# One expert phase of 40 blocks in place of two of 24, with the routing steps placed one round earlier

## What was changed

There is one expert phase: after all four batches are routed, one table covers 40 blocks (32 and one for each expert), with one set of padding rows. Routing of batches 0 and 1 starts in round 5 in place of round 6, and a batch's count and place steps stand apart from its choose step, in a later schedule slot. Routing of batch 3 and its scatter come before the first block. The block code is no more written out for every block: TensorE, ScalarE, VectorE and SyncE run turns of 8 blocks in a hardware loop (Fori). TensorE runs 14 products on zeros (WARM_MOE) ahead of its first block. Results are loaded and added for all four batches after the last block. The prefix sum over experts in the table takes three steps in place of seven. The low-rank net has a new order of stages, norm 10 moves from ScalarE to VectorE, and the end steps of layer 1's rounds stand earlier.

```diff
-ROUTE_AT = {(6, 0): [("stats", 0)], (6, 1): [("tile 0", 0), ("tile 1", 0)], (6, 2): [("tile 2", 0)],
-            (6, 3): [("tile 3", 0)], (6, 4): [("transpose", 0)], (6, 5): [("logits", 0)], (6, 6): [("exp", 0), ("choose", 0)],
-            (6, 7): [("stats", 1), ("count", 0), ("place", 0)],
-            (7, 0): [("tile 0", 1)], (7, 1): [("tile 1", 1), ("tile 2", 1)], (7, 2): [("tile 3", 1)], (7, 3): [("transpose", 1)],
-            (7, 4): [("logits", 1)], (7, 5): [("exp", 1), ("choose", 1)], (7, 6): [("count", 1), ("stats", 2)],
-            (7, 7): [("place", 1)]}
-ON_VECTOR = (0, 1, 2, 4, 5, 6, 7, 8, 9)
-WARM_BEFORE = 4
+ROUTE_AT = {(5, 6): [("stats", 0)], (5, 7): [("tile 0", 0), ("tile 1", 0)], (6, 0): [("tile 2", 0), ("tile 3", 0)],
+            (6, 1): [("transpose", 0)], (6, 2): [("logits", 0)], (6, 3): [("exp", 0)],
+            (6, 5): [("stats", 1), ("choose", 0)], (6, 7): [("tile 0", 1), ("tile 1", 1)],
+            (7, 0): [("tile 2", 1), ("tile 3", 1), ("count", 0), ("place", 0)], (7, 1): [("transpose", 1)], (7, 2): [("logits", 1)],
+            (7, 3): [("exp", 1), ("choose", 1)], (7, 5): [("stats", 2), ("count", 1)], (7, 6): [("place", 1)]}
+ON_VECTOR = (0, 1, 2, 4, 5, 6, 7, 8, 9, 10)
+WARM_BEFORE, WARM_MOE = 4, 14
...
-BETWEEN = [("values", 3, 3), ("evac", 3, 1), ("fp", 2), ("hidden", 0), ("nt", 3, 1), ("norm", 3, 1), ("bt", 3), ("fq", 0), ("hidden", 1),
-           ("ot", 3), ("o", 3), ("resid", 3), ("fo", 0), ("stats", 8), ("stats", 7), ("fq", 1), ("hidden", 2), ("apply", 8),
-           ("tr", 4), ("xt", 4), ("q", 4), ("qh", 4), ("ql", 4), ("fo", 1), ("apply", 7), ("ftr", 3), ("fp", 3), ("stats", 9),
-           ("fq", 2), ("hidden", 3), ("apply", 9), ("fo", 2), ("tr", 5), ("xt", 5), ("q", 5), ("qh", 5), *tiles_of(4, range(4)),
-           ("fq", 3), *tiles_of(4, range(4, 8)), ("fo", 3), *tiles_of(4, range(8, 16)), ("exp table",), ("mt", 4), ("mx", 4),
-           ("ql", 5), ("stats", 10), ("apply", 10), ("tr", 6), ("xt", 6), ("v", 1, 3), *tiles_of(5, range(6))]
-
+BETWEEN = [("values", 3, 3), ("evac", 3, 1), ("hidden", 0), ("nt", 3, 1), ("norm", 3, 1), ("ftr", 2), ("bt", 3), ("ot", 3),
+           ("fp", 2), ("hidden", 1), ("fq", 0), ("o", 3), ("resid", 3), ("fo", 0), ("stats", 8), ("stats", 7), ("hidden", 2),
+           ("fq", 1), ("apply", 8), ("tr", 4), ("xt", 4), ("q", 4), ("qh", 4), ("fo", 1), ("apply", 7), ("ql", 4), ("ftr", 3),
+           ("stats", 9), ("fp", 3), ("fq", 2), ("hidden", 3), ("apply", 9), ("fo", 2), ("tr", 5), ("xt", 5), ("q", 5), ("qh", 5),
+           *tiles_of(4, range(4)), ("stats", 10), ("fq", 3), *tiles_of(4, range(4, 8)), ("fo", 3), ("exp table",),
+           *tiles_of(4, range(8, 12)), ("ql", 5), *tiles_of(4, range(12, 16)), ("apply", 10), ("mt", 4), ("mx", 4),
+           ("tr", 6), ("xt", 6), ("v", 1, 3), *tiles_of(5, range(6))]
...
-    return (4, 5, 5) if r % BATCH >= BATCH - 2 else (5, 6, 7)
+    return (4, 5, 5) if r % BATCH >= BATCH - 2 or r > BATCH else (5, 6, 7)
...
-PHASES, RESULTS_AT = 2, 36
-
-
-def blocks(*which):
-    return [("block", n) for n in which]
-
-
-LATE = [("values", LAST, 3), ("evac", LAST, 1), *(("route", "tile %d" % t, B2) for t in range(TILES)),
-        ("nt", LAST, 1), ("norm", LAST, 1), ("bt", LAST), ("ot", LAST), ("table", 0), ("route", "transpose", B2),
-        ("o", LAST), ("resid", LAST), ("route", "stats", B3), ("pads",), ("route", "logits", B2), ("route", "exp", B2),
-        ("route", "choose", B2), ("route", "count", B2), ("warm", 6), ("first rows",), ("route", "place", B2), *blocks(0),
-        *(("route", "tile %d" % t, B3) for t in range(TILES)), *blocks(1), ("route", "transpose", B3), *blocks(2),
-        ("route", "logits", B3), *blocks(3), ("route", "exp", B3), *blocks(4), ("route", "choose", B3), *blocks(5),
-        ("route", "count", B3), *blocks(6), ("route", "place", B3), *blocks(7, 8), ("table", 1), *blocks(*range(9, 40)),
-        ("combine", 0), *blocks(40, 41, 42), ("combine", 1), *blocks(*range(43, 48)), ("last blocks",),
-        ("combine", 2), ("combine", 3)]
+def tiles_routed(b):
+    return [("route", "tile %d" % t, b) for t in range(TILES)]
+
+
+LATE = [("values", LAST, 3), ("evac", LAST, 1), *tiles_routed(B2), ("nt", LAST, 1), ("norm", LAST, 1), ("bt", LAST), ("ot", LAST),
+        ("route", "transpose", B2), ("o", LAST), ("resid", LAST), ("route", "stats", B3), ("route", "logits", B2),
+        ("route", "exp", B2), ("warm", 2), ("route", "choose", B2), *tiles_routed(B3), ("route", "transpose", B3),
+        ("route", "logits", B3), ("route", "count", B2), ("route", "exp", B3), ("route", "place", B2), ("warm", 2),
+        ("route", "choose", B3), ("route", "count", B3), ("route", "place", B3)]
...
+CHOOSE_PARTS = ("choose 0", "choose 1", "choose 2", "choose 3")
 TOKENS = BATCH * SEQ
 TOKEN_TILES = BATCH * TILES
-REGION = TOKENS // PHASES + 128
+REGION = TOKENS + 128
 ROW = DIM + 2 * EXPERTS
 GOES, WEIGHT = DIM, DIM + EXPERTS
-PHASE_BLOCKS = TOKENS * TOPK // PHASES // 128 + EXPERTS
-BLOCKS = PHASES * PHASE_BLOCKS
-SPARE = EXPERTS
-PHASE_ROWS = EXPERTS * REGION + SPARE * 128
-PHASE_TILES = TOKEN_TILES // PHASES
+BLOCKS = TOKENS * TOPK // 128 + EXPERTS
+SPARE = BLOCKS - TOKENS * TOPK // 128
...
-        yt = [probs[:, i:i + 2].rearrange("p s n -> p (s n)") for i in (0, 2, 8, 0)]
+        yt = probs[:, 0:8].rearrange("p (b s) n -> p b (s n)", b=BATCH)
...
+            pad_experts(sp, range(0, EXPERTS, 2))
+            sp.wait_ge(pads_sent, 16 * (EXPERTS + 1))
+            for b in range(BATCH):
+                sp.wait_ge(rows_sent[b], 16 * TILES * TOPK)
+            sp.wait_ge(table_done, 1)
+
+            def load_blocks(turn):
+                for u in range(UNROLL):
+                    n = turn * UNROLL + u
+                    first = sp.value_load(blk_row[0:1, bass.ds(n, 1)], min_val=0, max_val=EXPERTS * REGION + (SPARE - 1) * 128)
+                    wait(sp, ys_weighed, n - UNROLL + 1)
+                    sp.dma_start(rows[:, u], sorted_rows[bass.ds(first, 128), :]).then_inc(rows_in[u], 16)
+
+            load_blocks(0)
+            with sp.Fori(1, TURNS) as turn:
+                load_blocks(turn)
+            for u in range(UNROLL):
+                sp.wait_ge(ys_sent[u], 16 * TURNS)
+            for b in range(BATCH):
                 src = results[2 * SEQ * b:2 * SEQ * (b + 1), :].rearrange("(p m) d -> p (m d)", p=128)
-                sp.dma_start(yt[b], src).then_inc(yt_in[b], 16)
-
-            def store(b):
+                sp.dma_start(yt[:, b], src).then_inc(yt_in[b], 16)
+            for b in range(BATCH):
                 sp.wait_ge(x_final, b + 1)
                 sp.dma_start(out[b], x[:, b]).then_inc(x_out, 16)
...
-            norm(3 * BATCH)
-            norm(3 * BATCH + 1)
-            scatter_rows(0)
-            norm(3 * BATCH + 2)
-            scatter_rows(1)
-            norm(3 * BATCH + 3)
-            scatter_rows(2)
-            for n in range(7):
-                send_results(n)
...
+            for b in range(BATCH):
+                norm(3 * BATCH + b)
+                if b:
+                    scatter_rows(b - 1)
+            scatter_rows(BATCH - 1)
...
+            pad_experts(act, range(1, EXPERTS, 2))
+            act.wait_ge(table_done, 1)
+            hidden_blocks(0, first=True)
+            with act.Fori(1, TURNS - 1) as turn:
+                hidden_blocks(turn)
+            e = hidden_blocks(TURNS - 1)
+            for u in (UNROLL - 2, UNROLL - 1):
+                weigh(BLOCKS - UNROLL + u, u, e[u])
...
-            def block_table(phase):
+            def block_table():
 
                 V = nc.vector
-                last, t0, t1 = offset[0:1, phase, PHASE_TILES], phase * TURNS // PHASES, (phase + 1) * TURNS // PHASES
-                block_no, digit, block_row = (iota[:, i * PHASE_BLOCKS:(i + 1) * PHASE_BLOCKS] for i in (0, 1, 2 + phase))
-                whole = iota[:, 4 * PHASE_BLOCKS:]
-                V.tensor_copy(pad_at[:, phase], last).then_inc(pads_known, 1)
-                chained(V.tensor_tensor(counts[:], last, offset[0:1, phase, 0], ALU.subtract))
+                last = offset[0:1, TOKEN_TILES]
+                block_no, block_row, digit = (iota[:, i * BLOCKS:(i + 1) * BLOCKS] for i in range(3))
+                whole = iota[:, 3 * BLOCKS:]
+                V.tensor_copy(pad_at[:], last).then_inc(pads_known, 1)
+                chained(V.tensor_tensor(counts[:], last, offset[0:1, 0], ALU.subtract))
 
                 chained(V.tensor_tensor(blk_cmp[:], counts[:].unsqueeze(2).to_broadcast([1, EXPERTS, 16]),
                                         whole.unsqueeze(1).to_broadcast([1, EXPERTS, 16]), ALU.is_gt))
-                chained(V.tensor_reduce(blk_end[:], blk_cmp[:], AX.X, ALU.add))
-                for e in range(1, EXPERTS):
-                    chained(V.tensor_tensor(blk_end[:, e:e + 1], blk_end[:, e:e + 1], blk_end[:, e - 1:e], ALU.add))
-                ends = blk_end[:].unsqueeze(1).to_broadcast([1, PHASE_BLOCKS, EXPERTS])
```

(183 more changed lines are left out.)

33 lines of the change are left out of this document (13 added, 20 removed).

## The program it belongs to

```python
logits = x_flat @ gate_w.T
probs = softmax(logits)
topk_probs, topk_idx = top_k(probs, 2)
hidden = relu(einsum('th,ehf->tef', x_flat, w1) + b1[None])
all_out = einsum('tef,efh->teh', hidden, w2) + b2[None]
gathered = take_along_axis(all_out, topk_idx[:, :, None], axis=1)
y_flat = sum(gathered * topk_probs[:, :, None], axis=1)
```

## Baseline

| quantity | value |
|---|---|
| time, median of 3 runs | 407.88 us (406.26 to 412.71) |
| profiled execution, its own time | 406.39 us |
| its span | 404.6 us |
| TensorE matmul busy | 304.1 us (75%) |
| VectorE busy | 209.8 us (52%) |
| ScalarE busy | 198.4 us (49%) |
| GpSimd busy | 143.0 us (35%) |
| granted TensorE clock, mean | 0.899 |

### One profiled run, no edit

How to read it: one execution, slowest core, us unless ns; L and a number is a source line. 1 busy time by engine, 2 the same in 40 slices (tenths; PEclk the granted TensorE clock), 3 DMA queues, 4 the chain that set the end, 5 groups by cost and what they waited for, 6 DMA issues and landing times.

```text
span 404.6 us, 7108 instructions
## 1 busy us (share of the span) xinstructions
PE 304.1 (75%) x1794; PEld 204.4 (51%) x1794; DVE 209.8 (52%) x732; ACT 198.4 (49%) x485; POOL 143.0 (35%) x189
## 2 busy tenths in 40 slices
PE   6888788888666664888877965569659976999960
PEld 3344354444243231535444433248559966998950
DVE  7676465736415455546555358433764533556522
ACT  7114665765543322385664833016336662766750
POOL 5670610403205103240010735335357541545450
PEclk9998999999986896699999798578978996999995
DMA  7323020169000211022000102211113232252314
GB/s 232 130 89 109 12 79 5 48 218 386 2 2 0 81 52 32 2 83 79 6 0 5 36 23 79 69 51 51 50 57 89 72 90 61 71 175 71 103 39 163
DMA packets 19698, 30.37 MB, mean 75 GB/s; under 512 B 4354, under 2 KB 12586, under 8 KB 19370
## 3 DMA queue, kind: packets, MB, share of 16 engines
q1 hardware_dynamic: 16490, 23.59, 17.6%
q0 software_dynamic: 2608, 5.67, 4.0%
q10 hardware_dynamic: 560, 0.65, 0.5%
HBM read 15.54 MB, written 8.91 MB: 60 GB/s over the span
## 4 chain that ended last, share of the span: by engine, by line
PE 53%; DVE 20%; issue 8%; ACT 7%; DMA 4%; POOL 4%; SPq 2%; DVEq 1%; ACTq 0%; POOLq 0%
PE mring L1257 9%; PE sc L1265 8%; PE nd L1209 7%; PE sc L1196 6%; PE mring L1185 5%; DVE maxima L942 4%; PE ring L1174 3%; DVE xn L902 3%; PE ring L1310 2%; PE sc L1281 2%; PE ring L1218 2%; PE ring L1325 2%; DVE ln_stats L890 2%; ACT probs L756 2%; POOL ln_pow L658 2%
## 5 line engine op out<-in xcount | busy, mean ns | idle before, releaser
L756 ACT ACTIVATE probs<-sc 77x512 f32<-77x512 f32 x128 | 68.3, 589 | 47.2 <-PE sc L1196 47.2
L862 ACT ACTIVATE probs<-mring,e_b 128x128 f32<-128x128 f32 x192 | 54.8, 368 | 65.3 <-PE mring L1257 65.3
L942 DVE TENSOR_REDUCE maxima<-mring 128x4 f32<-128x308 f32 x128 | 56.3, 474 | 44.1 <-PE mring L1185 40.9
L729 POOL DMA_INDIRECT results<-probs,goes_to x48 | 48.3, 1006 | 57.6 <-ACT probs L854 55.7
L1257 PE MATMUL mring<-xs,hid 128*128 128x128 f32 x384 | 55.8, 292 | 14.4 <-DVE hid L1124 14.2
L1257 PEld LDWEIGHTS mring<-xs,hid 128*128 128x128 f32 x384 | 50.7, 206 | 16.3 <-DVE hid L1124 16.2
L654 POOL TENSOR_SCALAR ln_var<-ln_mv 128x4 f32<-128x4 f32 x16 | 3.8, 241 | 152.5 <-DVE ln_mv L893 152.4
L1265 PE MATMUL sc<-w,probs 128*128 x384 | 55.0, 289 | 0.6 <-ACT probs L862 0.5
L1196 PE MATMUL sc<-qs,ka 128*77 128x512 f32 x128 | 49.8, 465 | 4.6 <-ACT probs L756 4.6
L1185 PE MATMUL mring<-ka,qs 128*128 128x308 f32 x128 | 42.7, 383 | 12.0 <-DVE maxima L942 10.4
L1265 PEld LDWEIGHTS sc<-w,probs 128*128 128x128 f32 x384 | 48.8, 199 | 2.4 <-issue 1.5
(11 more groups left out here) (140 smaller groups left out, 424.3 us busy)
## 6 DMA issues: line engine op xcount, KB each, us to landing
qs<-qh SPq DMA_DIRECT2D x16, 256.0 KB, 2.4
w<-in_w SPq DMA_DIRECT2D x2, 2048.0 KB
hid<-sorted_rows SPq DMA_DIRECT2D x48, 72.0 KB, 1.9
qs<-ql SPq DMA_DIRECT2D x8, 256.0 KB, 2.4
probs<-results SPq DMA_DIRECT2D x4, 512.0 KB, 4.6
sorted_rows<-in_pad_rows SPq DMA_DIRECT2D x2, 576.0 KB
x<-in_x SPq DMA_DIRECT2D x4, 256.0 KB, 4.4
out<-x SPq DMA_DIRECT2D x4, 256.0 KB, 2.3
```

What stands on the lines that cost most here:

```text
L729: pool.indirect_dma_start(out=results, out_offset=bass.IndirectOffsetOnAxis(ap=goes_to[:, u:u + 1], axis=0), in_=ys[:, u], in_offset=None) ...
L756: nc.scalar.activation(probs[0:CTX, g % PROB_SLOTS], sc[0:CTX, g % SC_BANKS], ACT.Exp).then_inc(exp_done, 1)
L862: ins = nc.scalar.activation(ht[:, u % 2, i], mring[:, u % 2, 128 * i:128 * i + 128], ACT.Relu, bias=e_b1[:, bass.ds(e[u] * FF_BLOCKS + i, ...
L942: drains(nc.vector.tensor_reduce(maxima[:, r % 2, t, c::GROUPS], src, AX.X, ALU.max), "a", r, i)
```

## On the chip

Change in run time: -8.5%.

| kernel | median | lowest to highest |
|---|---|---|
| before | 409.4 us | 406.26 to 412.71 |
| after | 374.41 us | 371.07 to 374.7 |

The ratio is 0.9152 with a 95% interval of 0.9075 to 0.9229: 35.0 us less. The profiled execution after took 371.07 us, its span is 368.8 us. A profiled execution can lie some 3 us off its kernel's median (before, 406.39 us beside medians of 409.4 to 410.3 us).

The account below looks back on a forecast made before the run. The prediction took the chain after the last attention round (routing, scatter, TensorE's expert blocks, results) as the bound: 283.5 + 87 + 23 = 393.5 us of span, less some 4, plus 1.8 to time: 391 us, range 379 to 403.

Parts of the forecast that it names:

- rest: Span after the expert blocks, counted from the last block's first product: 23 us, from 18.7 us before and some 4 us more.
- The orders: Ahead of the expert blocks: earlier routing and the new order between the layers should give back some 4 us.
- the first table taken away: Before the last routing: without the first table, batch 3's residual comes some 5 us earlier, near 247 us.
- Routing laid open: Ahead of the first block: batch 2's places, 16 indirect DMAs (21 us), first rows; first product 14 us later than before.
- The blocks: Expert blocks on TensorE: 40 at 2.0 us, plus 3 us and 4 us: 87 us, 29 less than before.
- The lost 18 us: Between blocks before the change: 18 us lost from 319.32 to 337.70 us, awaiting the second phase's padding and rows.
- The tail: From the last block's first product to the end: 18.7 us before, some 4 us more for four batches' results.
- The way to slower: TensorE idles through the scatter, its clock stays low for 16 blocks, 32 us more: about 420 us; slower 0.09.

## Afterwards

### Why the prediction had the right direction and about half of the gain

The prediction said 391 us, 379 to 403, where 407.88 us had been measured before. The kernel took 374.41 us against 409.4 us, below the range. The main cause of the gain is the new order of work ahead of the expert blocks: with all new orders put into the kernel before and its two phases kept, it took 389.73 us against 409.97 us, 20.2 us less. The single phase of 40 blocks with the old orders took 397.38 us, 12.6 us less. The ratios of the two, 0.9525 and 0.9676, make 0.9216 together, which lies in the interval of the whole change (0.9075 to 0.9229).

The predicted span of 389.5 us (393.5 less 4) against the 368.8 us of the profiled execution falls into four terms:

| term | predicted | profile after |
|---|---|---|
| batch 3's residual at | 243 us | 227.24 us |
| from there to the first block's product | 36.5 us | 41.7 us |
| first to last block's product | 87 us | 80.6 us |
| rest | 23 us | 19.3 us |

**The orders, the step that failed.** The prediction allowed some 4 us for earlier routing and the new order between the layers, and 5 us for the first table taken away ahead of the last residual. Measured, the order between the layers alone gave 11.0 us, and routing from round 5 on with the earlier end steps another 9.2 us. The table taken away shows as 2.7 us and not 5: with the single phase and the old orders, the time from the last exponentials to batch 3's residual fell from 11.9 to 9.2 us. The prediction took the orders for small shifts and read no row ahead of the last routing, though TensorE's waits stood there before: between the layers, the last values of layer 0 behind a transpose that waited for VectorE, and 4.8 us idle ahead of the transpose of norm 10, which waited for ScalarE; in the rounds of layer 1, 5.7 us idle ahead of the counts of the two batches routed within them (1.5 us with the new orders). With only the head of the order between the layers changed, so that these values and the first hidden products go first, the kernel took 403.48 us against 410.31 us; with only its tail changed, where norm 10 moves to VectorE and comes earlier, the ratio was 0.9925 and the 4.8 us wait was gone. TensorE kept the order of its list: the values' product started at 106.52 us, right behind the transpose at 105.93 us, and at 104.34 us in the kernel where the transpose comes later. "ScalarE/VectorE/GpSimdE queues are strict FIFO", says the Trainium skill, page "PSUM — Partial Sum Buffer", section "Engine vs sequencer instructions", and of matmuls that they start and complete in program order. For TensorE this trace agrees, by the two times just given.

**Routing laid open, mis-sized by 5 us.** The path was right: batch 2's places, then the scatters of two batches, then the first rows. Batch 2's places came 15.1 us after the residual (242.31 less 227.24) where 12 were predicted. The choice for batch 2 was ready at 232.9 us, but its count ran only at 239.13 us, because in TensorE's order it stands behind batch 3's transposes and logits; TensorE sat idle for 5.85 us ahead of these transposes, waiting for batch 3's norm, and GpSimd for 8.72 us ahead of the first scatter. No run moves that count ahead. The 16 indirect DMAs took 20.1 us where 21 were predicted (242.59 to 262.67 us, 1.27 us from one to the next). Landing and first rows took 6.3 us and not 3.5 (262.67 to 268.96 us): 1.3 us for the rest of the landing, 0.9 us on SyncE, 1.8 us for the load of the rows and 2.2 us for the transpose and VectorE's copies ahead of the product. The landing of the last scatter shows as 2.30 us from its issue. The Trainium skill, page "DMA: Bandwidth & Descriptors", section "Anatomy of one DMA — SWDGE (gpsimd) path", puts the fixed cost of such a DMA at about 2.0 us, mostly the receipt of the last write. The trace agrees with that size; how it divides is not shown here.

**The blocks, mis-sized by 6 us.** The predicted sum was 40 blocks at 2.0 us, 3 us for slow first products and 4 us for the loop. There are 39 steps from the first product to the last, a block within a turn took 1.95 us over the 29 steps there and not 2.0, the turns of the loop cost some 3.3 us over all four boundaries (1.9 us of it TensorE's idle time, the rest slower products right behind) and not 4, and the slow first products about 1.3 us and not 3.

**The lost 18 us, misread.** The prediction said that 18 us were lost before while the second phase's padding and rows were awaited. TensorE was idle for 6.1 us there; the rest of the gap between the two rows of the chain (319.32 and 337.70 us) was filled with blocks that the chain does not list. With the pads issued earlier and nothing else changed, the kernel took 403.53 us against 409.97 us, 6.4 us less. The sum did not use the 18 us, since it priced 40 blocks afresh, so the error lies in the account of the gain and not in the time. The prediction also took the last block but one, at 385.86 us, for the last, which started at 387.48 us, so that its 116 us are 118.0. The account by the rows: the blocks' stretch fell by 37.4 us (118.0 to 80.6), of which eight blocks less make 15.5 us (8 x 1.94), the wait for rows 6.1 us, and the waits for VectorE behind the first block, which had batch 3's routing, the second table and the first additions between the blocks, 10.4 us (14.2 us less the 3.86 us ahead of the first product; none after). The loop's boundaries take 3.3 us back. Of the remaining 9 us or so, as an estimate from the same rows, about 3.5 us were products that ran slower right behind such waits (as in the profile before at 300.82 us with 2.07 and 1.71 us and at 337.70 us with 1.71 us for groups that take 0.89; the granted clock was 0.50, its lower level of 1.2 GHz, from 300.8 to 304.0 us) and about 2 us batch 3's own routing products on TensorE; the last 3 us or so are spread over many steps and were not traced.

**The tail, mis-sized by 4 us.** The predicted 23 us were the 18.7 us of before, counted from the last block but one, and 4 us. From the last block the tail took 17.1 us before and 19.3 us after: it grew by 2.2 us. VectorE added the first three batches while the fourth was still landing:

```profile
363.37 0.68 DVE L1123 TENSOR_TENSOR x<-x,probs 128x512 f32<-128x512 f32 x1
364.08 0.69 DVE L1125 TENSOR_TENSOR x<-x,probs 128x512 f32<-128x512 f32 x1
364.98 0.69 DVE L1123 TENSOR_TENSOR x<-x,probs 128x512 f32<-128x512 f32 x1 [0.20 <-DMA probs<-results]
365.70 0.69 DVE L1125 TENSOR_TENSOR x<-x,probs 128x512 f32<-128x512 f32 x1
```

These are the last rows of VectorE's timeline after: it waited 0.20 us for the last batch's rows, and only that batch's two additions come behind them. From the issue of the first load to the rows that VectorE waited for last it took 7.8 us (357.21 to 364.98) and 3.7 us before (395.36 to 399.06), but the additions of one batch less, some 1.4 us, stood behind them.

**The way to slower did not come.** It had TensorE's clock stay low for the first 16 blocks, which was to give about 420 us. Over the blocks' stretch the granted clock after was 0.97 of full speed, and of the eight-product groups only the first two were clearly slow (2.07 and 1.71 us against 0.89 us). In these first 4 us (268.9 to 272.9 us) the granted clock was 0.50, its lower level of 1.2 GHz; it was 0.58 in the 7.3 us ahead of them, in which TensorE was busy for 0.96 us. The 14 products on zeros had ended at 260.0 us, and TensorE then sat idle for 6.9 us; no run leaves them out, so what they are worth is not shown.

What stays open: earlier routing and the earlier end steps were not run apart. Of their 9.2 us, 4.2 us are the shorter waits ahead of the counts; against the kernel with the order between the layers alone, TensorE was also busy for 2.9 us less over the same matmuls of the rounds, at a granted clock of 0.97 and not 0.91, for which no run shows the reason. Nor were the parts of the single phase (the loop, the one table, the products on zeros) run apart.

### What to carry to other kernels

A changed order of stages in engines that work in order is to be priced like any other change: for each stage that moves, look up in the timeline which instruction waited behind it, and on which engine. Parts of a large diff that look like a tidy-up can be the larger half of the gain. A gap between two rows of one engine in the chain of waits is not idle time of that engine; its busy time in that stretch, or its own timeline, tells how much of it is. In the same way the last row of a kind in the chain need not be the last in the kernel: here the chain before left out the last block's first product.

### What the runs showed of the hardware beyond that

A loop in hardware in place of 48 blocks written out cost TensorE little: at the four boundaries between turns of eight blocks it sat idle for 1.9 us in all, 0.71 us at most, and with the slower products right behind them they cost about 3.3 us, an estimate from steps of 2.4 to 2.9 us there, up to 2.15 us right behind them and 1.95 us within a turn.
